# GpSimd's remainders of the middle terms without the wait for the attention factors

## The edit

The function `gated` and its call go. It made GpSimd wait, before the first remainder of the coming task, until VectorE had written the attention factors of the task that is two slots behind (`link` reaches `behind.links + 2` when L1042 has run). The wait for the rounding, inside `rest`, stays, as does the order of GpSimd's instructions.

```diff
-            def gated(t):
-
-                behind = follower(t.n - 1, 2)
-                if behind and behind.layer and not t.late:
-                    pool.wait_ge(link, behind.links + 2)
-
...
                 follows = near is not None and not near.late
                 if follows:
-                    gated(near)
                     rest(near, 0, first_rest)
                 if quad:
                     joint_end(quad)
```

## The computation

```python
for idx in range(L):                                   # L = 8
    x = relu(conv_general_dilated(x, conv_w[idx], (1, 1), 'SAME') + conv_b[idx])
    seq = x.mean((-2, -1))
    ht, ct = _dsu(seq, ht, ct, p)                       # gates from small matrices
    if idx != 0:
        hx, cx = ht[0], ct[0]                           # those of image 0
        k = k * _dsu(k, hx, cx, p)[0]
        v = v * _dsu(v.mean((-2, -1)), hx, cx, p)[0][..., None, None]
    q = x.mean((-2, -1))
    w = softmax(einsum('bc,btc->bt', q, k) / sqrt(C))
    x = x + einsum('bt,btchw->bchw', w, v)              # the attention
    k, v = append(k, q), append(v, x)
```

## Where the time went without the edit

| what | value |
|---|---|
| median of 3 runs | 1982.28 us (1979.91 to 1985.13) |
| profiled execution, its own time | 1988.26 us |
| its span | 1986.5 us, granted TensorE clock 0.97 |
| busy share PE / DVE / ACT / POOL | 93% / 86% / 68% / 50% |
| POOL mid_lo L1198, 512 instructions | 545.5 us busy, median 1026 ns, at most 2109 ns |
| DVE end_terms L1019, 224 instructions | median 909 ns, at most 1771 ns |
| PE L575 waiting for DVE hist_all L1059 | 64.8 us in 79 waits |

### Profiler output for the unedited kernel

How to read it: one execution, slowest core, us unless ns; L and a number is a source line. 1 busy time by engine, 2 the same in 40 slices (tenths; PEclk the granted TensorE clock), 3 DMA queues, 4 the chain that set the end, 5 groups by cost and what they waited for, 6 DMA issues and landing times.

```text
span 1986.5 us, 34723 instructions
## 1 busy us (share of the span) xinstructions
PE 1846.8 (93%) x10715; PEld 1784.7 (90%) x10715; DVE 1713.3 (86%) x3155; ACT 1343.8 (68%) x3499; POOL 983.5 (50%) x1554
## 2 busy tenths in 40 slices
PE   7998888889999999999999999999999999999985
PEld 7988888888999899999999999999999999999975
DVE  5667777897888998999998888998988987899999
ACT  5676655556777667777777777767777767777653
POOL 3444454444555455455545555555455554554533
PEclk8999888899999999999999999999999999999988
DMA  7765554466666666666676667666666677666553
GB/s 220 201 190 136 163 140 115 129 165 180 169 183 179 178 172 184 176 186 187 183 187 179 184 175 187 185 185 184 186 179 185 176 209 184 174 170 169 146 141 90
DMA packets 86441, 343.18 MB, mean 173 GB/s; under 512 B 10410, under 2 KB 10484, under 8 KB 86260
## 3 DMA queue, kind: packets, MB, share of 16 engines
q1 hardware_dynamic: 49396, 238.19, 35.6%
q0 software_dynamic: 36864, 102.78, 28.0%
HBM read 219.03 MB, written 19.14 MB: 120 GB/s over the span
## 4 chain that ended last, share of the span: by engine, by line
PE 57%; DVE 31%; issue 5%; ACT 4%; POOL 2%; DMA 1%; DVEq 0%; ACTq 0%; SPq 0%; POOLq 0%
PE banks L575 53%; DVE hist_all L1059 13%; DVE banks L1059 7%; DVE end_terms L1019 2%; DVE mid_terms L1012 2%; DVE banks L992 2%; DVE mid_terms L1013 2%; PE banks L681 1%; DVE factors L1042 1%; PE banks L626 1%; ACT end_hi L870 1%; ACT end_lo L871 1%; POOL mid_lo L1198 1%; DMA hist_all<-in_x 1%; PE banks L669 1%
## 5 line engine op out<-in xcount | busy, mean ns | idle before, releaser
L1198 POOL TENSOR_TENSOR mid_lo<-mid_terms,mid_hi 128x392 fp32r<-128x392 f32 x512 | 545.5, 1082 | 288.3 <-DVE factors L1042 227.2
L575 PE MATMUL banks<-mid_hi,w_hi 128*128 128x378 f32 (+1 forms) x1536 | 561.3, 365 | 88.5 <-DVE hist_all L1059 64.8
L575 PE MATMUL banks<-end_hi,end_weight 128*128 128x378 f32 (+1 forms) x3072 | 604.3, 347 | 11.2 <-DVE banks L992 11.0
L575 PEld LDWEIGHTS banks<-end_hi,end_weight 128*128 128x128 f32 x3072 | 551.8, 194 | 16.6 <-issue 15.9
L1211 POOL DMA_DIRECT2D end_lo<-end_terms x256 | 227.6, 889 | 621.3 <-ACT end_lo L871 608.5
L575 PE MATMUL banks<-mid_lo,w_hi 128*128 128x378 f32 (+1 forms) x1536 | 525.4, 342 | 0.0
L575 PE MATMUL banks<-mid_hi,w_lo 128*128 128x378 f32 (+1 forms) x1536 | 524.8, 342 | 0.0
L575 PEld LDWEIGHTS banks<-mid_hi,w_hi 128*128 128x128 f32 x1536 | 294.9, 192 | 117.7 <-DVE hist_all L1059 87.5
L1059 DVE SCALAR_TENSOR_TENSOR hist_all<-hist_all,factors 128x784 f32<-128x784 f32 x368 | 387.6, 1053 | 3.6
L883 ACT ACTIVATE banks<-banks,conv_bias 128x784 f32<-128x784 f32 x217 | 192.3, 886 | 226.6 <-PE banks L575 226.1
L1059 DVE SCALAR_TENSOR_TENSOR banks<-hist_all,factors,banks 128x784 f32<-128x784 f32 x311 | 322.4, 1037 | 5.5
(11 more groups left out here) (91 smaller groups left out, 1727.8 us busy)
## 6 DMA issues: line engine op xcount, KB each, us to landing
end_weight<-end_weights SPq DMA_DIRECT2D x256, 768.0 KB, 4.2
end_lo<-end_terms POOLq DMA_DIRECT2D x256, 392.0 KB, 4.0
hist_all<-in_x SPq DMA_DIRECT2D x32, 392.0 KB, 5.0
out<-hist_all SPq DMA_DIRECT2D x32, 392.0 KB, 5.5
end_weights<-hist_all SPq DMA_DIRECT2D x8, 768.0 KB, 4.0
hist_all<-in_L_conv_conv_w SPq DMA_DIRECT2D x8, 576.0 KB, 4.6
hist_all<-in_L_conv_ih_w SPq DMA_DIRECT2D x1, 48.0 KB
hist_all<-in_L_conv_hh_w SPq DMA_DIRECT2D x1, 48.0 KB
```

Of the source, the lines that this page charges most:

```text
L575: mm = nc.tensor.matmul(bank[:, o0 * HALF:o1 * HALF], w[:, row, :], terms[:, (o0 + row - 1) * HALF:(o1 + row - 1) * HALF], start=fresh and ...
L1198: nc.gpsimd.tensor_tensor(mid_lo[t.n % 2][:, m, :], mid_terms[t.n % 2][:, m, :], mid_hi[t.n % 2][:, m, :].bitcast(f32), ALU.subtract).then ...
```

## A guess before measuring

The prediction took TensorE and VectorE to share the bound; some 12 us of VectorE loss reaching the end, less 3 to 6 us from earlier remainders, made about 8 us more: 1990 us, range 1977 to 2005 us.

## Measured

New time over old: 1.0734, so slower.

The changed kernel takes 2128.81 us (median of 4 runs, 2120.64 to 2135.62) against 1981.43 us before (median of 4 runs, the three of the table above and one more): 1.0734 times the time, 95% interval 1.0704 to 1.0763, or 147 us more. The forecast of 1990 us had the direction and missed the size by far.

A forecast was written before the change was run, and what follows sets the result against it.

The forecast's parts named there:

- the direction: Whole kernel: slower, 1990 us; chance of slower by over 0.3% 0.53, within 0.3% 0.28, faster by over 0.3% 0.19.
- TensorE and VectorE share the bound, and GpSimd's own waiting counts for little: Chain of waits: 57% TensorE, 31% VectorE, 2% GpSimd; TensorE waits for remainders only five times, 4.1 us in all.
- An earlier start gives 3 to 6 us back: Remainders standing on the chain: starting them earlier was to return 3 to 6 us in all.
- Remainders and VectorE's work disturb each other, and VectorE pays: Remainders running across the start of VectorE's end terms: 0.65 us of overlap was to cost VectorE 0.4 us, say 0.5 us.
- The victim is the end terms, in one slot of eight: Slots with the long wait, some 30 in all: the first remainder would run across the start of VectorE's end terms.
- in the other two kinds of slot the short wait costs nothing: Slots with a short wait: end terms are nearly through when the rounding ends, so no loss was counted there.
- Each hit costs 0.5 us, 30 hits, 15 us of VectorE time: End terms in long-wait slots: 30 times 0.5 us, about 15 us of VectorE time.
- The proportional estimate: End terms at 1046.94: 0.36 us of remainder left cost 0.23 us; by that proportion 0.65 us of overlap costs 0.4 us.
- Most of VectorE's loss reaches the end: Slots where VectorE has no gap and TensorE waits for its attention: some 12 of about 15 us reaches the end.

## Looking back

### Why the prediction had the direction and missed the size

The main cause of the 147 us: without the wait, GpSimd's remainders, about 1.03 us each, run while VectorE comes to its factors and pooled terms. Both read two tensors from SBUF, and in the slots looked at each is held until a remainder ends. Their means rose from 231 and 230 ns to 448 and 409 ns, 83 us together, on an engine that has 41% of the chain. The end terms gave 24 us more, and 32 us with their smaller form (35.5 to 43.0 us). With one input of the pair taken from PSUM, the changed kernel took 2055.46 us against 2003.1 us for the kernel before with the same inputs (one run): about 95 of the 147 us are the pair's. With a wait for the end terms added, which guards those, it took 1999.81 us (one run), and nothing of the loss was left that one run can tell.

Point by point:

- *TensorE and VectorE share the bound, and GpSimd's own waiting counts for little.* Right. GpSimd no longer waited 227.2 us for the factors, and the kernel gained nothing: TensorE's wait for remainders went from 4.1 us to 3.5 us.
- *An earlier start gives 3 to 6 us back.* Not seen. With remainders of 8 columns, where nothing is held up for long, the kernel without the wait took 1954.1 us and the one with it 1949.94 us, one run each.
- *Remainders and VectorE's work disturb each other, and VectorE pays.* Right in kind (GpSimd pays too, 582.4 us for its remainders instead of 545.5), and the sign of the result comes from it.
- *The victim is the end terms, in one slot of eight; in the other two kinds of slot the short wait costs nothing, since the end terms are nearly through.* This is the step that failed. In those slots the remainder that starts as the end terms come to their close is still running when the factors come up. In the one looked at the pair cost 1.44 us more, with a GpSimd wait of only 0.77 us removed. The forecast looked for overlap with the long VectorE instruction and passed over two of 0.22 us, as if a short instruction could only lose a share of its own length.
- *Each hit costs 0.5 us, 30 hits, 15 us of VectorE time.* It was 127.8 us. In the trace after, 81 factors and 46 pooled terms took over 0.3 us (3 and 6 before), and 49 of the large end terms over 1 us (25 before). Spread over the 93 waits that the change removed, that is 1.4 us for each. The proportional estimate, 0.23 us lost for 0.36 us of overlap, also read the rows wrongly. The loss is what is left of the running remainder, less 0.1 to 0.2 us: 0.23 us lost with 0.36 us left, 0.59 with 0.78 (factors), 0.84 with 0.98 (end terms), 0.85 with 1.04 (pooled terms). And two remainders in a row can each hold one instruction. Even the end terms, in the slot of the long wait, lost 0.84 us and not 0.5, since the first remainder had itself been held up and ran until 1094.20.
- *Most of VectorE's loss reaches the end.* Right, as far as the totals show: 127.8 us more busy, 142.4 us more span, and TensorE's wait for the attention up from 64.8 us to 133.2 us. The granted TensorE clock was also lower, 0.95 against 0.97, and TensorE's matmuls took 45 us more busy time; what part of the longer span that is was not tested.

The Trainium skill has the rule in SBUF — State Buffer, section "SBUF: two separate sides": VectorE and GpSimd share a pair of ports as an exclusive lock, whichever starts first has it for the whole instruction, and a VectorE instruction with two SBUF inputs needs it against a GpSimd instruction that reads SBUF. The traces here agree: factors of two elements took 1.03 us beside a remainder of 1.02 us that began 0.02 us earlier, and 0.22 us with one input in PSUM.

### What to carry to other kernels

Before moving work of GpSimd, list the VectorE instructions with two SBUF tensors in the stretch where it will run, the tiny ones first: here one lost up to 0.85 us to a GpSimd instruction of 1.02 us, whatever its own size, and 2.4 us where several of those ran back to back. A wait that looks needless can be a guard that places one engine's long work beside the other's harmless instructions; here it released the remainders when the pair was nearly through, in front of steps that accumulate in PSUM. Where such a guard is in the way, one operand from PSUM or a shorter GpSimd instruction takes the cause away instead; here both were tried only with kernels that compute something else or less.

### What was not expected of the hardware

The length of the victim does not matter: factors of two elements per partition took up to 1.03 us in the slots shown, as long as the remainder of 392 columns beside them. Nor does a hold always end with the remainder in progress. The longest factors in the trace of the changed kernel took 2642 ns, for one element per partition:

```profile
100.63 4.25 POOL L1198 TENSOR_TENSOR mid_lo<-mid_terms,mid_hi 128x392 fp32r<-128x392 f32 x4
102.26 2.64 DVE L1042 SCALAR_TENSOR_TENSOR factors<-weights,inv_sum,state 128x1 f32<-128x1 f32 x1
```

Four remainders ran back to back until 104.88. The factors came up during the second and ended at 104.90, behind the fourth. In the slots shown before, VectorE's instruction got in between two remainders; what decides that no run here shows.

A remainder that began 0.02 us ahead of the factors was enough to make them stand still. The reverse also shows: two remainders took 3.01 us instead of 2.02 with VectorE's work around and between them.
